# Four node blocks at a time in the edge network's output product, and padded edges with different source numbers

## The edit

The output product goes by groups of four blocks (six of four and one of one). Each division, now one DVE instruction for a group, signals once a group. PE writes four transposes side by side in one PSUM bank, ACT instead of DVE copies the group out, four products go to one other bank, and DVE adds the whole group at once. PE issues the transposes of group g ahead of the products of group g-1. Two banks and two copies are used in turn for each kind, as before. Apart from that, the padded edges now have sources 0, 1, 2, ... instead of 0; their destination, type and weight stay.

```diff
--- before.py
+++ after.py
@@ -57,6 +57,7 @@
 SCL = SCT * P
 VW = OK + H2
 XC = 5
+UW = 4
 ST_AT = 18000
 
 
@@ -190,6 +191,7 @@
         area = sb("area", [P, AREA])
 
 
+        UG = [(w, min(UW, NW - w)) for w in range(0, NW, UW)]
         XW_AT, SC_AT, Q_AT, U_AT, H_AT = (i * NW for i in range(5))
 
         LD_C = 2 * S10 + 11
@@ -374,7 +376,7 @@
         pB_z = c.take(P)
         pB_acc = c.take(NW * VW)
         pB_r = c.take(NW * H2)
-        pB_uT = [c.take(P) for _ in range(2)]
+        pB_uT = [c.take(UW * P) for _ in range(2)]
         pB_n = c.take(D * 4)
 
 
@@ -853,6 +855,11 @@
                 nc.scalar.activation(pB_acc[:, ds(w * VW, VW)], ps[:, 0, 0:VW], ACT.Copy).then_inc(S("accB"), 1)
             barrier(act, 9)
 
+            for g, (w, n) in enumerate(UG):
+                act.wait_ge(S("u_tr"), w + n)
+                if g >= 2:
+                    act.wait_ge(S("node_mm"), U_AT + UG[g - 1][0])
+                nc.scalar.activation(pB_uT[g % 2][:, 0:n * P], ps[:, g % 2, 0:n * P], ACT.Copy).then_inc(S("u_out"), n)
             act.wait_ge(S("bn_var"), 1)
             nc.scalar.activation(pB_n[:, 0:D], pB_n[:, 0:D], ACT.Sqrt).then_inc(S("bn_sd"), 1)
             act.wait_ge(S("ln_var"), 3)
@@ -1353,17 +1360,15 @@
             r3 = pB_r.rearrange("p (w h) -> p w h", h=H2)
             L(V.tensor_scalar(r3, ac3[:, :, OK:VW], 1e-16, None, ALU.add))
             L(V.reciprocal(r3, r3))
-            for w in range(NW):
-                u3 = ac3[:, w, 0:OK].rearrange("p (h c) -> p h c", h=H2)
-                V.tensor_tensor(u3, u3, r3[:, w, :].unsqueeze(2).to_broadcast([P, H2, OK // H2]), ALU.mult
+            for w, n in UG:
+                u4 = ac3[:, w:w + n, 0:OK].rearrange("p w (h c) -> p w h c", h=H2)
+                V.tensor_tensor(u4, u4, r3[:, w:w + n, :].unsqueeze(3).to_broadcast([P, n, H2, OK // H2]), ALU.mult
                                 ).then_inc(S("upd"), 1)
-            for w in range(NW):
-                dve.wait_ge(S("u_tr"), w + 1)
-                if w >= 2:
-                    dve.wait_ge(S("node_mm"), U_AT + w - 1)
-                V.tensor_copy(pB_uT[w % 2], ps[:, w % 2, 0:P]).then_inc(S("u_out"), 1)
-                dve.wait_ge(S("node_mm"), U_AT + w + 1)
-                V.tensor_tensor(t1[:, w, :], self_o[:, w, :], ps[:, 2 + w % 2, 0:D], ALU.add).then_inc(S("u_add"), 1)
+            for g, (w, n) in enumerate(UG):
+                dve.wait_ge(S("node_mm"), U_AT + w + n)
+                V.tensor_tensor(t1[:, w:w + n, :], self_o[:, w:w + n, :],
+                                ps[:, 2 + g % 2, 0:n * D].rearrange("p (w d) -> p w d", d=D), ALU.add
+                                ).then_inc(S("u_add"), n)
             dve.wait_ge(S("u_add"), NW)
 
             V.tensor_reduce(out=pB_n[:, 0:D], in_=t1[:, :, :].rearrange("p w d -> p d w"), axis=AX.X, op=ALU.add
@@ -1655,15 +1660,24 @@
                    ).then_inc(S("winB"), 1)
             barrier(pe, 9)
 
-            for w in range(NW):
-                pe.wait_ge(S("upd"), w + 1)
-                if w >= 2:
-                    pe.wait_ge(S("u_out"), w - 1)
-                tr(ps[:, w % 2, 0:P], pB_acc[:, w * VW:w * VW + OK]).then_inc(S("u_tr"), 1)
-                pe.wait_ge(S("u_out"), w + 1)
-                if w >= 2:
-                    pe.wait_ge(S("u_add"), w - 1)
-                mm(ps[:, 2 + w % 2, 0:D], pB_uT[w % 2], wout[:, :]).then_inc(S("node_mm"), 1)
+            for g in range(len(UG) + 1):
+                if g < len(UG):
+                    w, n = UG[g]
+                    pe.wait_ge(S("upd"), g + 1)
+                    if g >= 2:
+                        pe.wait_ge(S("u_out"), UG[g - 1][0])
+                    for k in range(n):
+                        last = tr(ps[:, g % 2, k * P:(k + 1) * P], pB_acc[:, (w + k) * VW:(w + k) * VW + OK])
+                    last.then_inc(S("u_tr"), n)
+                if g >= 1:
+                    w, n = UG[g - 1]
+                    pe.wait_ge(S("u_out"), w + n)
+                    if g >= 3:
+                        pe.wait_ge(S("u_add"), UG[g - 2][0])
+                    for k in range(n):
+                        last = mm(ps[:, 2 + (g - 1) % 2, k * D:(k + 1) * D], pB_uT[(g - 1) % 2][:, k * P:(k + 1) * P],
+                                  wout[:, :])
+                    last.then_inc(S("node_mm"), n)
             for r in range(2):
                 pe.wait_ge(S("bn_in"), r + 1)
                 mm(ps[:, 4, 0:D], ones[:, :], pB_n[:, 0:D]).then_inc(S("bn_mm"), 1)
@@ -1702,8 +1716,12 @@
     for name, a in inputs.items():
         a = np.ascontiguousarray(a)
         if name in _ROWS:
-            fill = NP if name == "dst" else 0
-            rows = np.concatenate([a, np.full((NTR * P - E,), fill, a.dtype)]).reshape(NTR, P)
+            pad = np.zeros((NTR * P - E,), a.dtype)
+            if name == "dst":
+                pad[:] = NP
+            if name == "src":
+                pad[:] = np.arange(NTR * P - E) % N
+            rows = np.concatenate([a, pad]).reshape(NTR, P)
             given[name] = rows
 
             given[name + "_cols"] = np.ascontiguousarray(rows[0:NT].T)
```

## The computation

```python
edge_index = jnp.stack([src, dst])
x = _layernorm(x + _L0_gnn_ref(x, W0, edge_weight, src, dst, edge_type), axis=-1)
x = _layernorm(x + _L1_gnn_ref(x, Wh, weight, src, dst), axis=-1)
x = _layernorm(x + _L2_gnn_ref(x, edge_attr_64, edge_attr_9, ..., edge_index), axis=-1)
x = _layernorm(x + _L3_gnn_ref(x, edge_index, W3, b3), axis=-1)

def _L0_gnn_ref(X, W, A, src, dst, etype):
    XW = jnp.einsum('nf,rfo->rno', X, W)
    msg = XW[etype, src] * A[:, None]
    return jax.ops.segment_sum(msg, dst, num_segments=X.shape[0])

def _L2_gnn_ref(...):                      # the edge network, its end
    denom = jax.ops.segment_sum(ex, edge_src, num_segments=n)
    alpha = ex / (denom[edge_src] + 1e-16)
    upd = jax.ops.segment_sum(v * alpha[..., None], edge_src, num_segments=n)
    upd = upd.reshape(n, OV) @ W_out       # n x 128 times 128 x 64
    out = tfn_features @ W_self + upd
    mu = out.mean(axis=0)
    var = out.var(axis=0)
    return (out - mu) * jax.lax.rsqrt(var + EPS_BN) * gamma + beta
```

## Where the time went without the edit

| what | value |
|---|---|
| time, median of 3 runs | 4730.45 us (4720.62 to 4735.12) |
| the profiled execution's own time | 4725.87 us |
| its span | 4723.2 us |
| busy: PE, DVE, ACT, POOL | 86%, 77%, 34%, 57% |
| 880 gathers of layer 0 (L658), each | 1046 ns busy on POOL, 2.4 us median to landing |
| idle time of DVE before L1101 | 221.9 us, 218.0 of it ended by those gathers |
| idle time of DVE in the output product | 19.5 us, all before L1366 |

### One profiled run, no edit

The page is one execution under the profiler, slowest core; times in us unless marked ns, Lnnn a source line. Parts: engine busy times, 40 slices in busy tenths (PEclk is TensorE's granted clock), DMA queues, the critical chain, the costliest instruction groups (busy, mean ns, idle before and its releaser), DMA issues. The chain is left out here.

```text
span 4723.2 us, 103231 instructions
## 1 busy us (share of the span) xinstructions
PE 4065.1 (86%) x28716; PEld 3436.0 (73%) x28717; DVE 3652.8 (77%) x7829; ACT 1619.9 (34%) x3517; POOL 2689.8 (57%) x2488
## 2 busy tenths in 40 slices
PE   6877787777769699999999999999999975777667
PEld 3444444444459599999999999999999973556532
DVE  5777777777665589999999999999999997776631
ACT  2222223333224244444444444444444441000000
POOL 3777777777600177777777777777777741000000
PEclk7999999999989799999999999999999987888778
DMA  4111122222425343333323222222222222433245
GB/s 128 24 38 45 52 58 65 72 73 83 68 83 202 125 79 83 80 83 80 83 80 84 80 84 79 84 79 84 80 84 80 84 51 74 119 113 107 75 151 195
DMA packets 283456, 409.86 MB, mean 87 GB/s; under 512 B 68095, under 2 KB 173503, under 8 KB 276832
## 3 DMA queue, kind: packets, MB, share of 16 engines
q1 hardware_dynamic: 204272, 300.76, 19.5%
q0 software_dynamic: 79120, 108.36, 11.1%
HBM read 307.40 MB, written 103.11 MB: 87 GB/s over the span
## 5 line engine op out<-in xcount | busy, mean ns | idle before, releaser
L1418 PE MATMUL ps<-area 128*128 128x391 bf16 (+4 forms) x8706 | 1488.4, 311 | 392.5 <-DVE area L1099 195.5
L1418 PEld LDWEIGHTS ps<-area 128*128 128x128 bf16 (+1 forms) x8706 | 1032.3, 158 | 845.3 <-DVE area L1099 293.8
L658 POOL DMA_INDIRECT area<-d_xw,xwi_t x880 | 920.8, 1046 | 268.7 <-issue 224.6
L692 POOL DMA_INDIRECT area<-d_q,dst_t x784 | 894.9, 1141 | 239.0 <-issue 239.0
L686 POOL DMA_INDIRECT area<-d_x,src_t x784 | 831.4, 1060 | 274.8 <-issue 238.6
L1418 PE MATMUL ps<-c_a,xh 128*128 128x256 f32 x3920 | 970.6, 283 | 0.0
L784 ACT ACTIVATE xh<-ps 128x640 fp32r<-128x640 f32 x784 | 553.7, 706 | 1115.0 <-PE ps L1422 1007.4
L1418 PE MATMUL ps<-c_b,xh 128*128 128x256 f32 x3136 | 783.9, 282 | 0.0
L1422 PE MATMUL ps<-ident,area 128*128 128x128 f32 (+2 forms) x4744 | 689.6, 277 | 69.8 <-DMA area<-d_adj 29.0
L1418 PEld LDWEIGHTS ps<-c_a,xh 128*128 128x128 f32 x3920 | 745.7, 190 | 0.0
L1205 DVE TENSOR_TENSOR xl<-ps,xh 128x640 fp32r<-128x640 f32 x784 | 644.6, 822 | 27.8 <-ACT xh L784 0.5
(11 more groups left out here) (297 smaller groups left out, 4391.1 us busy)
## 6 DMA issues: line engine op xcount, KB each, us to landing
area<-d_adj SPq DMA_DIRECT2D x50, 1562.5 KB, 6.4
area<-d_v SPq DMA_DIRECT2D x220, 256.0 KB, 2.7
area<-in_edge_attr SPq DMA_DIRECT2D x392, 128.0 KB
d_v<-area SPq DMA_DIRECT2D x196, 256.0 KB
d_adj<-area SPq DMA_DIRECT2D x50, 782.0 KB, 3.4
area<-d_xw,xwi_t POOLq DMA_INDIRECT x880, 2.4
area<-d_x,src_t POOLq DMA_INDIRECT x784, 2.6
area<-d_q,dst_t POOLq DMA_INDIRECT x784, 2.9
```

The source lines that it names most:

```text
L658: pool.indirect_dma_start(out=p3_msg[i % RM], out_offset=None, in_=d_xw, in_offset=bass.IndirectOffsetOnAxis(ap=xwi_t[:, i:i + 1], axis=0) ...
L692: pool.indirect_dma_start(out=p8_qg[t % G], out_offset=None, in_=d_q, in_offset=bass.IndirectOffsetOnAxis(ap=dst_t[:, t:t + 1], axis=0)).t ...
L1418: return nc.tensor.matmul(out, lhsT, rhs, start=start, stop=stop, **kw)
```

## Forecast, written ahead of the run

The output product was taken as bound by a round trip per block, not an engine, and layer 0's last slots by slow gathers of one row. 18.5 us plus 7 us made 25.5 us less: 4705 us, range 4692 to 4717.

## Measured

Faster: a run takes 0.64% less time than it did.

| | before | after |
|---|---|---|
| time, median | 4725.23 us (5 runs, 4720.62 to 4735.12) | 4696.81 us (5 runs, 4692.12 to 4706.87) |
| ratio | | 0.9936, 95% interval 0.9923 to 0.9950 |
| span of the profiled execution | 4723.2 us | 4690.2 us |
| busy PE, DVE, ACT, POOL | 86%, 77%, 34%, 57% | 86%, 78%, 35%, 55% |

The kernel became faster by 0.64% (0.50% to 0.77%), about 30 us by the ratio, 28.4 us by the medians. The busy shares hardly move: what went was waiting. The lines of the new kernel are numbered differently: the division is L1365, PE's transposes record L1427 and its products L1423, ACT's copies are L862, the additions L1369, the gathers of layer 0 L660 and the scaling of a gathered row L1108.

A forecast was written before the change was run, and what follows sets the result against it.

The forecast's parts named there:

- The round trip was the bound: Output product: each block's transpose, copy, product and addition follow with little overlap, 1.29 us a block; afterwards PE's work sets the pace.
- The earlier start: Output product: the first group can start after its one division, about 4454.2, instead of behind all 25, 4458.6.
- PE's price: Output product after the change: PE's own work taken as 17 us, between bounds of 13.9 and 22.4 us.
- the tail: Output product: the last group's copy, product and addition, which nothing covers, 1.1 us.
- The upper bound: Output product: PE's busy time at half clock, 22.4 us.
- The lower bound: Output product: PE's 75 instructions at the full clock's 0.185 us each, 13.9 us.
- The padded edges: Layer 0's last slots: with different sources gathers land in 2.4 us instead of 6.9; 7 us less counted.
- The deduction for the pace of POOL: Layer 0: POOL still needs about 1.35 us for each gather, so only 7 us of the 8.5 count.
- Nothing from the edge network's own gathers: Edge network: the same gathers are prefetched and hidden there, so no gain.
- The way to the other side: No gain beyond 0.3%: PE keeps half clock and full busy time, slow landings stay; 13 us left, 4717 us; within 0.3% 0.10.

## Review

### Why the prediction was right

The main cause of the 28 us gained: the output product of the edge network no longer pays a round trip between PE and DVE for each of its 25 blocks. PE (TensorE) issues the next transposes ahead of the products that wait for a copy, and the copies are ScalarE's (ACT's) work and come seven times instead of 25, so PE's own 75 instructions set the pace. From the first division to the sum over nodes the stage took 16.74 us instead of 37.26, and with this part of the change alone the kernel took 4712.63 against 4735.39 us, 0.52% (0.35% to 0.69%) less. The rest is a table load of ACT that left the path (1.35 us) and the padded edges, whose gathers no longer repeat one row (about 9 us by the stage in the two traces).

**The round trip was the bound.** The prediction said that before the change it was not an engine but the chain of transpose, copy, product and addition that set the pace, 1.29 us a block, and that afterwards PE would. After the change PE was busy for 15.61 of 15.70 us, at 0.61 us a block. With groups of one block, so with the look-ahead and ScalarE's copies but no widening, 17.0 of the 20.5 us remained; with groups of four and no look-ahead, where the round trip comes seven times, 13.2 us did. Either makes the chain rare or hides it, and that is what was worth the time. Width on top of the look-ahead gave 0.02 us a block and, mostly, the removal of one stall of 2.67 us. In one link the prediction's chain was wrong: the transpose did not add its time. In the trace of before it ran beside the product and the addition of the block before and ended 0.05 us ahead of that addition, so the 1.29 us are product, addition, copy. The copy was held back twice over, by PE's order (transpose behind product) and by VectorE's (copy behind addition). By these rows, lifting only one of the two would have gained almost nothing at one block a group; that was not run. The earlier start, which the prediction named, is there too: the first copy came 1.77 us after the first division instead of 5.05, which is 3.3 of the 20.5 us.

**PE's price was taken from bounds, and both were off.** Forecast: the first group starts 0.7 us after the first division, then come 17 us of PE work and 1.1 us of copy, product and addition behind it. The 17 us lay between 13.9 us (75 instructions at 0.185 us, their price at full clock) and 22.4 us (PE's busy time before, at half clock). Measured: PE started 0.84 us after the first division, took 15.6 us from its first instruction to its last, at half clock throughout, and the node sum began 0.3 us behind it. So the stage gained 20.5 us where 18.5 were forecast: 1.4 us by PE's term, 0.8 us by the tail, less 0.2 us for the later start. The upper bound was too high by 7 us, because a lone matmul lasts longer than it costs in a row. A transpose of 128 columns lasts 0.42 us alone in the rows of before, and four in a row take 1.06 us, 0.21 us for each further one. The Trainium skill, "TensorE: Matmul & The Clock Gate", section "Step-by-step: what each phase is for", says the same: the drain of one matmul overlaps the fill of the next, and a single matmul can't hide it; this trace agrees, with 1.06 us for four against 4 times 0.42. The lower bound was none: its 0.185 us came from matmuls of 136 columns, and where PE ran at full clock in this stage (it did near the end when VectorE made the copies), 29 instructions took 3.2 us, 0.11 us each. So that 17 us, a value between two such bounds, came near the measured 15.6 is in part luck.

**A term was missing.** The table of ACT's square root, 1.28 us, moved out of the path, and DVE's wait for it fell from 1.67 to 0.32 us. It moved because ACT now makes the copies: with the copies on VectorE it stood behind its wait again, and DVE idled 1.67 us. The load's 1.28 us are what the Trainium skill, "ScalarE: Activation LUTs", section "What ACT_TABLE_LOAD costs", gives for the load itself (about 1283 ns). The same section adds a drain of about 1380 ns to each switch. On this path no such second piece is to be seen: the activation started at 4503.88, where the load that began at 4502.59 ended, and the whole gain was 1.35 us. By that section's figures it would have been about 2.7 us, an estimate; the measurement decides.

**The padded edges.** Forecast: gathers of one repeated row land in 6.9 us instead of about 2.4, POOL's own pace limits what is won, 7 us less. The slow landings are shown to come from the repeated row: a packet took 0.56 us with source 0 for all, the landing was 7.4 us with source 1500 for all, and 2.5 us with different sources. The deduction for the pace of POOL (GpSimd) is not borne out. POOL issued a gather every 1.36 us before and every 1.35 us after, so its last one came at the same time (1276.56 and 1276.83 us), and the last gathered row was used 9.1 us sooner. From the last issue to the last use it took 11.6 to 12.0 us in the three traces with one repeated row and 2.5 to 2.8 us in the five with several rows: about 9.2 us less, where the forecast had 8.5 us before it took 1.5 us off for POOL. When the last gather is issued, though, varies from run to run (1276.56 to 1284.37 us). So the last use came at 1288.55, 1290.88 and 1291.51 with one repeated row and at 1279.45 to 1286.86 with several, and the means, 1290.3 and 1283.4, lie 6.9 us apart. That this meets the forecast 7 is luck: it hangs on when the last gathers were issued, and no run shows that the sources have a part in that. By the whole time, with the new sources alone, it was 4729.64 against 4735.39 us, a ratio of 0.9988 with an interval of 0.9974 to 1.0002, so this part is shown in the stage and not resolved in the whole.

**Nothing from the edge network's own gathers.** That was forecast and fits: in the two traces the stretch from layer 0's sum to the first division took 3153.6 and 3153.2 us. It was not tested by itself. Over all traces the same stretch took 3153.6 to 3161.3 us with one repeated row and 3153.2 to 3170.6 us with several, so an effect of a few microseconds would not show.

**The way to the other side** was PE at half clock with its full busy time, together with slow landings that would stay. PE did stay at half clock. What kept the time from 4717 us is that PE's 75 instructions in an almost unbroken row took 15.6 us at half clock and not 22.4, and that the landings came from the repeated row.

The sum was 18.5 + 7 = 25.5 us, 4705 us. Measured were 28.4 us by the medians, 4696.81 us. Of the 8.2 us between the two times, 5.2 us lie in the starting point: the forecast counted from a median of 4730.45 us (3 runs), and over 5 runs it is 4725.23 us. The other 2.9 us are less than the 3.4 us that the output product with its batch norm gave beyond its forecast (21.9 us instead of 18.5).

### What to carry to other kernels

When a stage passes small blocks back and forth between two engines, compare the time of a block with the sum of its parts on the busiest engine: 1.29 us against 0.61 here. Issuing the next block's first step ahead of this block's last one, with the copies on an engine that is free, gave 17 us of the 20.5 without widening anything; widening to four, with the same copies, gave 13 us without the look-ahead. Look at every engine's order of work: here both PE's and VectorE's held the copy back. When pricing the new pace, take the distance between instructions that follow each other without a wait, not the busy time of lone ones. And give padding different indices: a gather whose 128 indices name one row took 7 to 8 times as long for each packet, and its cost shows where nothing is left to hide it.

### What the runs showed of the hardware

- Indirect gathers of 128 rows of 256 bytes from memory: 0.56 us a packet when all indices name the row of source 0 and 0.53 us with source 1500 (53.6% of 16 engines over 55 us for 896 packets), 0.083 us with 16 rows named 8 times each, 0.067 to 0.081 us in four traces with all different. Why one repeated row is slow is open.
- The granted clock of PE differed between two almost equal stages: it rose from 0.50 to 1.00 about 12 us after PE's first instruction in the output product with VectorE's copies (with one gap of 1.8 us in that time), while the one with ScalarE's copies stayed at 0.50 to 0.51 in three traces, with PE busy for 15.6 to 15.9 us with hardly a gap. The rows do not tell why.
- The profiled execution with the new sources alone had a span of 4731.3 us, 8 us more than that of the kernel before, though its median time over repeated runs was 6 us below that of the kernel before beside it: the unchanged stretch between layer 0 and the output product was 17 us longer in it (3170.6 against 3153.6 us). Parts of 10 us in a 4.7 ms program are read from the stage, not from two spans.
